# Storing the high and low parts of the projection weights as neighbouring elements

## What was changed

The two parts of a weight, high and low, were two planes of 3 x 512 elements for each slot. Now they are the innermost dimension, so that the high part of an element and its low part are neighbours of 4 bytes each, and a row of 128 weights of one part is read, and a row of 512 written, in steps of two elements. The size of the tile, the number of instructions and their order are the same. The parts of Q and K (`qk`), the values (`val_sp`), the output weights (`wo_sp`) and the tokens (`xT`) keep their planes.

```diff
--- before.py
+++ after.py
@@ -65,7 +65,7 @@
         ident = sb("ident", [P, P])
         ones = sb("ones", [P, P], f32r)
         w_raw = sb("w_raw", [P, 2, 3, NK * DH])
-        w_sp = sb("w_sp", [P, 2, 2, 3, NK * DH], f32r)
+        w_sp = sb("w_sp", [P, 2, 3, NK * DH, 2], f32r)
         wo_raw = sb("wo_raw", [P, 2, D])
         wo_sp = sb("wo_sp", [P, 2, 2, D], f32r)
         qk = sb("qk", [P, 2, 2, 2, SQ], f32r)
@@ -354,7 +354,7 @@
 
             def w_low(h, c):
                 pool.wait_ge(w_hi, 3 * h + c + 1)
-                low(w_sp[:, h % 2, LO, c], w_raw[:, h % 2, c], w_sp[:, h % 2, HI, c]).then_inc(w_split, 1)
+                low(w_sp[:, h % 2, c, :, LO], w_raw[:, h % 2, c], w_sp[:, h % 2, c, :, HI]).then_inc(w_split, 1)
 
             def wo_low(h):
                 pool.wait_ge(wo_hi, h + 1)
@@ -442,14 +442,14 @@
             def project(c, h, dst, at):
                 pe.wait_ge(w_split, 3 * h + c + 1)
                 for k in range(NK):
-                    mm = halves(dst, lambda f: w_sp[:, h % 2, f, c, k * DH:(k + 1) * DH],
+                    mm = halves(dst, lambda f: w_sp[:, h % 2, c, k * DH:(k + 1) * DH, f],
                                 lambda f: xT[:, f, k, at], k == 0, k == NK - 1)
                 return mm
 
             def first_part(c, dst, at, fw, fx, start, stop):
 
                 for k in range(NK):
-                    mm = nc.tensor.matmul(dst, w_sp[:, 0, fw, c, k * DH:(k + 1) * DH], xT[:, fx, k, at],
+                    mm = nc.tensor.matmul(dst, w_sp[:, 0, c, k * DH:(k + 1) * DH, fw], xT[:, fx, k, at],
                                           start=start and k == 0, stop=stop and k == NK - 1)
                 return mm
 
@@ -706,7 +706,7 @@
                 if h >= 2:
 
                     act.wait_ge((q_proj, k_proj, v_proj)[c], h - 1)
-                nc.scalar.activation(w_sp[:, h % 2, HI, c], w_raw[:, h % 2, c], ACT.Copy).then_inc(w_hi, 1)
+                nc.scalar.activation(w_sp[:, h % 2, c, :, HI], w_raw[:, h % 2, c], ACT.Copy).then_inc(w_hi, 1)
 
             def wo_high(h):
                 act.wait_ge(wo_loaded[h % 2], 16 * (h // 2 + 1))
@@ -959,7 +959,8 @@
             dve.wait_ge(w_hi, K + 1)
 
             dve.wait_ge(w_split, 1)
-            nc.vector.tensor_tensor(w_sp[:, 0, LO, K], w_raw[:, 0, K], w_sp[:, 0, HI, K].bitcast(fp32), ALU.subtract)\
+            nc.vector.tensor_tensor(w_sp[:, 0, K, :, LO], w_raw[:, 0, K], w_sp[:, 0, K, :, HI].bitcast(fp32),
+                                    ALU.subtract)\
                 .then_inc(w_split, 1)
             dve.wait_ge(q_own_hi, 1)
             nc.vector.scalar_tensor_tensor(qk[:, 0, 0, LO, own], q_own_ps[:, 0:OWN], SCALE,
```

## What the kernel has to compute

```python
def _L0_attn_ref(x, w_qkv, w_o):
    qkv = jnp.einsum('bsh,hf->bsf', x, w_qkv)      # x: (4, 512, 512) after the layer norm
    q, k, v = ...                                  # 16 heads x 128
    scores = jnp.einsum('bhqd,bhkd->bhqk', q, k) / jnp.sqrt(jnp.float32(D_HEAD))
    probs = jax.nn.softmax(scores, axis=-1)
    values = jnp.einsum('bhqk,bhkd->bhkd', probs, v)
    out = jnp.einsum('bsf,fh->bsh', values, w_o)
x = x + _L0_attn_ref(_layernorm(x), w_qkv, w_o)
x = x + _L0_xattn_ref(_layernorm(x), ctx, mask)
x = x + _L0_ffn_ref(_layernorm(x), W, bias, rw1, rb1, rw2, rb2, A, B, gates)
```

## Where the time went without the edit

| | us |
|---|---|
| median of 3 runs (226.04 to 253.4) | 226.82 |
| profiled execution, time | 225.75 |
| profiled execution, span of the slowest core | 224.2 |
| TensorE matmuls busy, 1114 | 216.5 (97%) |
| TensorE weight loads busy, 1114 | 182.2 (81%) |
| VectorE busy | 144.6 (65%) |
| ScalarE busy | 121.6 (54%) |
| GpSimd busy | 137.9 (62%) |

### One profiled run, no edit

One profiled execution on the slowest core, in us unless ns is written; L12 is line 12 of the kernel. 1 busy time (PEld: TensorE's weight loads), 2 busy tenths in 40 slices (PEclk: granted clock), 3 DMA queues, 4 the chain that ended last, 5 costly groups with the idle time before them and its releaser, 6 DMA issues.

```text
span 224.2 us, 4345 instructions; the slowest of 8 cores (223.0 to 224.2 us)
## 1 busy us (share of the span) xinstructions
PE 216.5 (97%) x1114; PEld 182.2 (81%) x1114; DVE 144.6 (65%) x324; ACT 121.6 (54%) x275; POOL 137.9 (62%) x146
## 2 busy tenths in 40 slices
PE   7699999999999999999999999999999999998995
PEld 6488888888887888888888888888888888676894
DVE  1764866565798686756675757565757568468553
ACT  2446757474709675756575757575756455134300
POOL 1445496867567879797969686868696923010400
PEclk9999999999999999999999999999999999999987
DMA  5944405677818070615141425152410100000002
GB/s 130 279 153 143 143 14 121 203 200 202 233 38 239 4 187 16 174 43 150 47 142 47 143 52 136 46 147 49 138 45 4 43 7 0 0 3 0 3 3 94
DMA packets 7609, 21.42 MB, mean 96 GB/s; under 512 B 1632, under 2 KB 2016, under 8 KB 7456
## 3 DMA queue, kind: packets, MB, share of 16 engines
q1 hardware_dynamic: 7296, 21.13, 33.5%
q10 hardware_dynamic: 288, 0.00, 0.1%
HBM read 20.61 MB, written 0.52 MB: 94 GB/s over the span
## 4 chain that ended last, share of the span: by engine, by line
PE 87%; DVE 5%; issue 2%; ACT 2%; DMA 1%; POOL 1%; DVEq 0%; ACTq 0%; POOLq 0%
PE score_ps L458 19%; PE k_ps L429 6%; PE k_ps L430 6%; PE k_ps L431 6%; PE q_ps L430 6%; PE q_ps L429 6%; PE q_ps L431 6%; PE out_ps L429 3%; PE out_ps L430 3%; PE out_ps L431 3%; PE vc_ps L431 3%; PE vc_ps L430 3%; PE vc_ps L429 3%; DMA x_rows<-in_x 1%; PE k_ps L452 1%
## 5 line engine op out<-in xcount | busy, mean ns | idle before, releaser
L353 POOL TENSOR_TENSOR w_sp<-w_raw,w_sp 128x512 fp32r<-128x512 f32 x47 | 62.7, 1340 | 7.2 <-ACT w_sp L709 3.4
L886 DVE TENSOR_REDUCE negm<-score_ps 128x1 f32<-128x512 f32 x63 | 43.0, 690 | 34.1 <-PE score_ps L458 33.7
L743 ACT ACTIVATE E<-score_ps,negm 128x512 f32<-128x512 f32 x63 | 43.3, 690 | 28.2 <-DVE negm L886 28.1
L458 PE MATMUL score_ps<-qk 128*128 128x512 f32 x189 | 48.6, 392 | 0.4 <-ACT E L743 0.4
L458 PEld LDWEIGHTS score_ps<-qk 128*128 128x128 f32 x189 | 34.3, 188 | 7.4 <-issue 1.0
L905 DVE SCALAR_TENSOR_TENSOR acc<-E,rz,acc 128x256 f32<-128x256 f32 x45 | 27.8, 618 | 8.2 <-DVE rz L893 8.2
L709 ACT ACTIVATE w_sp<-w_raw 128x512 fp32r<-128x512 f32 x48 | 29.9, 624 | 3.8 <-DMA w_raw<-in_w_first 3.8
L350 POOL TENSOR_TENSOR acc_sp<-acc,ones 128x256 fp32r<-128x256 f32 x15 | 9.2, 615 | 27.4 <-DVE acc L905 27.4
L430 PE MATMUL q_ps<-xT,w_sp 128*128 128x512 f32 x60 | 23.5, 392 | 0.0
L429 PE MATMUL q_ps<-xT,w_sp 128*128 128x512 f32 x60 | 23.5, 392 | 0.0
L431 PE MATMUL q_ps<-xT,w_sp 128*128 128x512 f32 x60 | 23.4, 389 | 0.0
(11 more groups left out here) (212 smaller groups left out, 425.1 us busy)
## 6 DMA issues: line engine op xcount, KB each, us to landing
w_raw<-in_wqkv SPq DMA_DIRECT2D x15, 768.0 KB, 6.0
wo_raw<-in_wo SPq DMA_DIRECT2D x16, 256.0 KB, 2.8
x_rows<-in_x SPq DMA_DIRECT2D x4, 256.0 KB, 4.5
W_raw<-in_WT SPq DMA_DIRECT2D x1, 1024.0 KB, 8.6
w_raw<-in_w_first SPq DMA_DIRECT2D x3, 256.0 KB, 7.0
xaw_raw<-in_xaw SPq DMA_DIRECT2D x1, 640.0 KB, 6.5
BT_raw<-in_BT SPq DMA_DIRECT2D x1, 512.0 KB, 6.5
bias_b<-in_bias SPq DMA_DIRECT2D x1, 256.0 KB, 4.4
```

The lines of the kernel that those rows point to most:

```text
L353: return nc.gpsimd.tensor_tensor(dst, src, hi.bitcast(fp32), ALU.subtract)
L458: return nc.tensor.matmul(score_bank(h, t)[:, :], qk[:, h % 2, 0, fq, t * P:(t + 1) * P], qk[:, h % 2, 1, fk, :], start=start, stop=stop)
L743: nc.scalar.activation(E[:, h % 2, t], score_bank(h, t)[:, :], ACT.Exp, bias=negm[:, h % 2, t:t + 1], accum_out=zsum[:, h % 2, t:t + 1])\
L886: nc.vector.tensor_reduce(negm[:, h % 2, t:t + 1], score_bank(h, t)[:, :], AX.X, ALU.max, negate=True).then_inc(max_ready, 1)
```

## Expected

TensorE's stream of matmuls was taken to bound the kernel; with no instruction, byte or streamed column changed, the terms summed to 16 heads x 0 = 0 us. The forecast was 227.0 us, range 225.5 to 236.0 us.

## Measured

Change in run time: +1.0%.

The changed kernel took 228.22 us (median of 9 runs) beside 226.24 us for the kernel before in the same rounds: a ratio of 1.0102, with a 95% interval of 1.008 to 1.0124. It is slower by 1%, which is inside 2%: 2.0 us between the two medians, 2.3 us by the ratio.

The account below looks back on a forecast made before the run.

Parts of the forecast that it names:

- TensorE bounds the kernel and the stream of matmuls is the head: Inside each head: TensorE always busy, its matmuls adding up to 11.2 us of the head's 11.24 us.
- If a load in steps of two keeps its pace, the sum is 0 us: Projection weight loads: taking every second element leaves matmul spacing unchanged, 16 heads x 0 = 0 us.
- Splits off the path: Splits on ScalarE (624 ns) and GpSimd (1,340 ns): made a head before use, with 1.7 us per head free.
- the growth by half: GpSimd's three subtractions: each 0.65 us longer, about 0.3 us a head over some ten heads, 3 us, thus 230 us.
- The strongest way to slower: Strided loads at half pace: the 192 value matmuls go from 0.12 to 0.24 us, 23 us in all, giving 250 us.

## Afterwards

### Why the prediction was right on the time and wrong on one term

**The main cause.** The kernel took 228.22 us in place of 226.24 because TensorE's weight loads of the projections became strided. With the strided loads alone, every write left as it was, it took 228.01 us beside 226.01; with the strided writes alone, and contiguous loads everywhere but in the first 48 matmuls of the first head, it took 226.16 us beside 226.01. The K matmuls, which stream 512 columns, come every 233 ns, not every 227, and the Q matmuls every 233, not every 229.

**TensorE bounds the kernel and the stream of matmuls is the head: right.** TensorE is busy for all of 70 to 110 us before and after, at full clock, and a head grew from 11.24 to 11.38 us. No wait explains it: the one that the traces record for TensorE inside these heads was 0.4 us before and 0.5 us after. Of a head's 0.14 us the twelve K matmuls gave 0.08 (6.5 ns each), the twelve Q matmuls 0.05 (4 ns each), and the twelve 512-column score and output matmuls right behind them, whose own loads stayed contiguous, together under 0.02. From the first to the last Q projection, 14 heads apart, the trace has 160.9 - 158.7 = 2.2 us (2.1 unrounded), nearly the whole loss of 2.0 to 2.3.

**"If a load in steps of two keeps its pace, the sum is 0 us": this is the step that failed.** It assumed that a load which is hidden behind 512 columns costs nothing, since the spacing follows the columns streamed. The load stayed shorter than the spacing (193 ns against 227) and kept its pace behind 256 columns, and the spacing behind 512 still grew. The term was 0 and measured 2.1 us over the 14 heads from the first to the last Q projection. The range of 225.5 to 236.0 us held the result, and so did the forecast of less than 2% either way, because the missing term happens to be small and not because it was foreseen; the point of 227.0 us was 1.2 us low.

**Splits off the path: right.** Strided writes made ScalarE's split 662 ns (623 before) and GpSimd's 1,314 ns (1,291 before) in the median, far from the growth by half that was priced at 3 us. With those splits and contiguous loads the ratio was 1.0007 (0.9995 to 1.0019). The Trainium skill, GPSIMD Engine Reference, section Performance pitfalls for Q7 kernels, puts its cliff for reads at a step of more than 8 bytes; the high part is read here at just 8 bytes, and the trace after agrees with 1,314 against 1,291 ns.

**The strongest way to slower, a load at half pace behind 256 columns: not here, but real one step further.** With loads of every second element the value matmuls stayed at 0.12 us. With loads of every fourth element, and all else as before, a load took 308 to 329 ns, value matmuls came every 0.23 us, and the kernel took 254.74 us: the forecast of 250 us for loads at half pace had the mechanism right. Its size is right only in part: it put 23 us on the value matmuls, 0.12 us each, and of the 28.7 us measured 6.1 came from the first head, whose Q and K matmuls stream 256 columns too, while in each later head the value matmuls gave 1.26 us and the Q and K matmuls, which were priced at nothing, 0.27. It named the wrong stride. The Trainium skill, Advanced Engine Details and Errata, section SBUF Cachelines, says that lines are of 16 bytes and that at least two hits on a line are needed for full pace. A step of two fp32 elements has two hits on a line and a step of four has one. The value matmuls agree, at 120 ns for the first and about 233 ns for the second; the 512-column matmuls do not quite, as a step of two cost them 4 to 6.5 ns each.

**What stays open.** Why a hidden load of step two lengthens a stream of 512 columns by some 6.5 ns, and one of 256 columns not at all. The recorded duration of the loads behind 512 columns grew by about the same, from 188 to 193 ns, which doesn't tell cause from effect. When only one load in three was strided (that of the low parts), the stretch of twelve K matmuls grew by 0.05 us, more than a third of 0.08, and the spacings next to contiguous loads grew too; the same 14 heads grew by only 0.8 us because the value matmuls and the scores behind them got shorter, which nothing here explains. So neighbours take part, as they would if the two reads of TensorE, of weights and of streamed columns, disturbed each other. That is argued, not shown.

### What to carry to other kernels

Where TensorE sets the time, keep the stationary operand contiguous: fp32r weights at a step of two elements cost 2% to 3% of every 512-column matmul (4 to 6.5 ns), though the load was hidden and no wait showed. A step of four elements must not stand behind streams of 256 columns, where it nearly doubled the spacing, from 0.12 to 0.23 us. Splits off the path took 2% (GpSimd) and 6% (ScalarE) longer with a write in steps of two and cost the kernel nothing that could be measured, so where one side has to be strided, let it be the writer.

### What the runs showed of the hardware

A price can sit in the spacing of matmuls with no wait, no gap and the same busy share: 40.00 of 40 us both times, with 203 and 201 matmuls in it on core 0. The distance of two starts tells it (227 and 233 ns), and the recorded durations only hint at it (K matmuls 389 and 394 ns, their loads 188 and 193). A load's recorded duration isn't its pace either. Contiguous loads of 188 to 192 ns followed each other at 0.12 us, loads of every second element (193 to 195 ns) too, and loads of every fourth element (329 ns) at 0.23 us.
